# Second mixture: experts on 256 slots each, filled by 0/1 products, results fetched by indirect DMA

### Which function is being tuned?

```python
def _moe_ffn(x, wr, w1, b1, w2, b2):
    T, D = x.shape
    C = int(np.ceil(CAP_FRAC * T))                 # 0.25 * 1024 = 256
    logits = x @ wr
    ...                                            # m1, m2: first and second choice, one-hot
    loc1 = jnp.cumsum(m1, axis=0) - 1.0
    loc2 = jnp.cumsum(m2, axis=0) - 1.0 + m1.sum(0, keepdims=True)
    m1 = m1 * (loc1 < C)
    m2 = m2 * (loc2 < C)
    ...                                            # t1, t2: gates; s1, s2: slots; v1, v2: kept or not
    buf = jnp.zeros((N_EXPERTS, C, D), x.dtype)
    buf = buf.at[top1, s1].set(x, mode='drop')
    buf = buf.at[top2, s2].set(x, mode='drop')
    h = jax.nn.relu(jnp.einsum('ecd,edf->ecf', buf, w1) + b1[:, None, :])
    y = (jnp.einsum('ecf,efd->ecd', h, w2) + b2[:, None, :]) * (1.0 - MOE_TOKEN_DROPOUT)
    y1 = y[top1, jnp.minimum(s1, C - 1)]
    y2 = y[top2, jnp.minimum(s2, C - 1)]
    return (t1 * v1)[:, None] * y1 + (t2 * v2)[:, None] * y2
```

### What does the change do?

`gathered_experts` takes the place of `experts` in the second mixture. For each expert a 0/1 table (token by slot) is compared out of the slot numbers that `route` now keeps; eight matmuls with it put the expert's tokens into 256 slots; both products run on these 256 columns; the slots' results go to a table in HBM. When all are stored, GpSimd issues 16 indirect DMAs (8 tiles, two choices) that fetch for every token its two rows, and VectorE adds them, times their gates, to `X`. TensorE runs idle products (`stay_busy`) meanwhile. `z` for this mixture now lies in the buffer of `qT`. The semaphores from 116 to 123 are no longer in the pool that stages share.

```diff
-    c["slot_number"] = np.broadcast_to(np.arange(P) + 1.0, (P, P))
+    c["slot_number"] = np.broadcast_to(np.arange(2 * P) + 1.0, (P, 2 * P))
+    c["first_row128"] = np.broadcast_to(np.arange(16) * 128.0, (P, 16))
+    c["first_row256"] = np.broadcast_to(np.arange(8) * 256.0, (P, 8))
...
                 if places is not None:
-                    nc.vector.tensor_tensor(run[:, src, :, :], run[:, src, :, :], hot, ALU.mult)
-                    dve.drain()
-                    nc.vector.tensor_tensor(places[:, :, :], run[:, src, 0:TILES, :], run[:, src, TILES:n, :], ALU.add)
+                    numbers = run[:, src, :, :] if kept is None else kept[1][:, :, :]
+                    nc.vector.tensor_tensor(numbers, run[:, src, :, :], hot, ALU.mult)
+                    dve.drain()
+                    nc.vector.tensor_tensor(places[:, :, :], numbers[:, 0:TILES, :], numbers[:, TILES:n, :], ALU.add)
...
+        slots_out = {n: nc.dram_tensor(f"slots_out_{n}", (2 * TOKENS, D), F32).ap() for n in ("L2f_",)}
+        env.gathered = [top.enter_context(nc.semaphore(f"gathered{t}")) for t in range(TILES)]
...
                 else:
-                    route(env, gates, gatesT, zT, env.w(layer + "r"), n, capacity, eps, DROP)
-                    experts(env, X, Y, zT, gates, gatesT, dram[layer + "experts"], *rest, onto=onto)
+                    kept = env.sb(s, "best_two", [P, 2, TILES, n]), env.sb(s, "numbers", [P, 2 * TILES, n])
+                    route(env, gates, gatesT, zT, env.w(layer + "r"), n, capacity, eps, DROP, places, products, kept)
+                    gathered_experts(env, X, Y, onto, z, scale2, shift2, gates, gatesT, places, kept, capacity,
+                                     slots_out[layer], dram[layer + "experts"], *rest)
...
+def gathered_experts(env, X, Y, onto, z, scale, shift, gates, gatesT, places, kept, capacity, y_dram, dram, b2,
+                     n_experts, hidden, func, times=1, ahead=2):
+    nc = env.nc
+    env.stage()
+    PS = env.PS
+    n_f = hidden // P
+    cols = hidden + n_f * D + n_f
+    C = capacity
+    slot_tiles = C // P
+    gathered, all_back = env.gathered, times * 2 * LOADED
+    XIN, SLOTS_OUT, HIDDEN, B2, SPARE = 0, (1, 4), (2, 3), (5, 6), 7
+    chosen, numbers = kept
+    slots = [P, TILES, C]
+    full = [P, 2 * TILES, n_experts]
+    with ExitStack() as s:
+        wt = [env.sb(s, f"expert{i}", [P, cols]) for i in range(ahead)]
+        slot_of = [env.sb(s, f"slot_of{i}", slots) for i in range(2)]
+        xinT = env.sb(s, "slots_inT", [P, C])
+        h = env.sb(s, "hidden", [P, n_f, C])
+        y = [env.sb(s, f"slots_out{i}", [P, slot_tiles, D]) for i in range(2)]
+        back = env.sb(s, "back", [P, 2, TILES, D])
+        work = env.sb(s, "row_work", full)
+        row_sum = env.sb(s, "row_sum", [P, 2 * TILES])
+        row = env.sb(s, "row", [P, 2 * TILES], mybir.dt.uint32)
+        gate = env.sb(s, "gate_of_choice", [P, 2 * TILES])
+        names = ("b2_done", "slots_known", "rows_known", "xin_done", "xin_ready", "fc1_done", "hidden_ready", "fc2_done",
+                 "y_ready")
+        S = {n: env.sem(s, n) for n in names}
+        loaded = [env.sem(s, f"expert_loaded{i}") for i in range(ahead)]
+        kept_out = [env.sem(s, f"y_stored{i}") for i in range(2)]
+        norm = onto(s)
+        with nc.Block() as block:
+            @block.sync
+            def _(sp):
+                for e in range(ahead):
+                    sp.dma_start(wt[e][:, :], dram[e, :, :]).then_inc(loaded[e], 16)
+                for e in range(n_experts):
+                    x = e % 2
+                    sp.wait_ge(S["y_ready"], e + 1)
+                    sp.dma_start(y_dram[e * C:(e + 1) * C, :].rearrange("(s p) d -> p s d", p=P), y[x][:, :, :]
+                                 ).then_inc(kept_out[x], 16)
+                    if e + ahead < n_experts:
+                        sp.wait_ge(S["fc2_done"], e + 1)
+                        sp.dma_start(wt[e % ahead][:, :], dram[e + ahead, :, :]).then_inc(loaded[e % ahead], 16)
+            @block.tensor
+            def _(pe):
+                def dispatch(e):
+                    pe.wait_ge(S["slots_known"], e + 1)
+                    for t in range(TILES):
+                        last = nc.tensor.matmul(PS[:, XIN, 0:C], z[:, t, :], slot_of[e % 2][:, t, :],
+                                                start=t == 0, stop=t == TILES - 1)
+                    last.then_inc(S["xin_done"], 1)
+                for t in range(TILES):
+                    last = nc.tensor.matmul(PS[:, B2[t // 4], (t % 4) * P:(t % 4 + 1) * P],
+                                            gatesT[0:n_experts, t * P:(t + 1) * P], b2[0:n_experts],
+                                            start=True, stop=True)
+                last.then_inc(S["b2_done"], 1)
+                stay_busy(env, 6, SPARE)
+                dispatch(0)
+                for e in range(n_experts):
+                    x, w = e % 2, e % ahead
+                    pe.wait_ge(loaded[w], (e // ahead + 1) * LOADED)
+                    pe.wait_ge(S["xin_ready"], e + 1)
+                    for f in range(n_f):
+                        last = nc.tensor.matmul(PS[:, HIDDEN[f // 2], f % 2 * C:(f % 2 + 1) * C],
+                                                wt[w][:, f * P:(f + 1) * P], xinT[:, :], start=True, stop=True)
+                        if f % 2 == 1:
+                            last.then_inc(S["fc1_done"], 1)
+                    if e + 1 < n_experts:
+                        dispatch(e + 1)
+                    else:
+                        stay_busy(env, 4, SPARE)
+                    pe.wait_ge(S["hidden_ready"], e + 1)
+                    if e >= 2:
+                        pe.wait_ge(S["y_ready"], e - 1)
+                    for i in range(slot_tiles):
+                        for f in range(n_f):
+                            at = hidden + f * D
+                            last = nc.tensor.matmul(PS[:, SLOTS_OUT[x], i * D:(i + 1) * D], h[:, f, i * P:(i + 1) * P],
+                                                    wt[w][:, at:at + D], start=f == 0, stop=f == n_f - 1)
+                    last.then_inc(S["fc2_done"], 1)
+                stay_busy(env, 18, SPARE)
+                for t in range(TILES):
+                    pe.wait_ge(gathered[t], all_back)
+                    stay_busy(env, 5, SPARE)
+                norm.on_tensor(pe)
+            @block.scalar
+            def _(act):
+                for e in range(n_experts):
+                    act.wait_ge(S["xin_done"], e + 1)
+                    nc.scalar.activation(xinT[:, :], PS[:, XIN, 0:C], ACT.Identity, bias=shift, scale=scale
+                                         ).then_inc(S["xin_ready"], 1)
+                    for f in range(n_f):
+                        if f % 2 == 0:
+                            act.wait_ge(S["fc1_done"], 2 * e + f // 2 + 1)
+                        at = hidden + n_f * D + f
+                        nc.scalar.activation(h[:, f, :], PS[:, HIDDEN[f // 2], f % 2 * C:(f % 2 + 1) * C], func,
+                                             bias=wt[e % ahead][:, at:at + 1])
+                    act.drain()
+                    act.sem_inc(S["hidden_ready"], 1)
+                norm.on_scalar(act)
+            @block.vector
+            def _(dve):
+                def know_slots(e):
+                    nc.vector.tensor_tensor(slot_of[e % 2][:, :, :], places[:, :, e:e + 1].broadcast_to(slots),
+                                            over(env.c("slot_number")[:, 0:C], 1, slots), ALU.is_equal
+                                            ).then_inc(S["slots_known"], 1)
+                def know_rows():
+                    hot = chosen[:, :, :, :].rearrange("p n t e -> p (n t) e")
+                    nc.vector.tensor_tensor(work[:, :, :], numbers[:, :, :], over(env.c(f"first_row{C}"), 1, full), ALU.add)
+                    dve.drain()
+                    nc.vector.tensor_tensor(work[:, :, :], work[:, :, :], hot, ALU.mult)
+                    dve.drain()
+                    nc.vector.tensor_reduce(row_sum[:, :], work[:, :, :], AX.X, ALU.add)
+                    dve.drain()
+                    nc.vector.tensor_scalar(row[:, :], row_sum[:, :], -1.0, 0.0, ALU.add, ALU.max
+                                            ).then_inc(S["rows_known"], 1)
+                    for n in range(2):
+                        nc.vector.tensor_tensor(work[:, n * TILES:(n + 1) * TILES, :], chosen[:, n, :, :], gates[:, :, :],
+                                                ALU.mult)
+                    dve.drain()
+                    nc.vector.tensor_reduce(gate[:, :], work[:, :, :], AX.X, ALU.add)
+                know_slots(0)
+                know_slots(1)
+                nc.vector.tensor_tensor(X[:, :, :], X[:, :, :], Y[:, :, :], ALU.add)
+                dve.drain()
+                dve.wait_ge(S["b2_done"], 1)
+                nc.vector.tensor_tensor(X[:, :, :], X[:, :, :],
```

(55 more changed lines are left out.)

### Where does the old version spend its time?

One profiled execution on the slowest core, in us unless ns is written; L12 is line 12 of the kernel. 1 busy time (PEld: TensorE's weight loads), 2 busy tenths in 40 slices (PEclk: granted clock), 3 DMA queues, 4 the chain that ended last, 5 costly groups with the idle time before them and its releaser, 6 DMA issues. The chain is left out here.

```text
span 1382.2 us, 47870 instructions
## 1 busy us (share of the span) xinstructions
PE 1234.8 (89%) x20817; PEld 906.8 (66%) x20817; DVE 708.4 (51%) x2265; ACT 510.0 (37%) x1371; POOL 131.9 (10%) x217
## 2 busy tenths in 40 slices
PE   6989877999888899889999999999877899987789
PEld 3767554877657899756766666666455577744566
DVE  3776575888775555423443334444556321346534
ACT  2444343666554333442222222221344134333233
POOL 2121101121100143200000000000000000000000
PEclk8999898999999899999999999999998899987889
DMA  7000000000000222000000000000023010000011
GB/s 287 2 1 2 1 3 1 2 2 2 2 2 2 64 90 82 10 3 5 5 4 5 4 5 4 4 5 4 1 48 79 31 46 30 15 1 2 2 39 38
DMA packets 8769, 32.23 MB, mean 23 GB/s; under 512 B 1073, under 2 KB 3121, under 8 KB 8322
## 3 DMA queue, kind: packets, MB, share of 16 engines
q1 hardware_dynamic: 8578, 29.41, 6.6%
HBM read 28.88 MB, written 0.53 MB: 21 GB/s over the span
## 5 line engine op out<-in xcount | busy, mean ns | idle before, releaser
L2155 PE MATMUL banks<-projected_ctx,probsT_spread 128*4 128x128 f32 x4096 | 132.8, 272 | 0.0
L2141 PE MATMUL banks<-scored_ctxT,h_spread 128*4 128x257 f32 x2048 | 125.9, 380 | 1.3 <-DVE h_spread L2259 0.7
L1024 ACT ACTIVATE probs<-banks,minus_top 128x257 f32<-128x257 f32 x192 | 88.9, 474 | 79.8 <-DVE minus_top L1057 79.8
L1744 ACT ACTIVATE hidden<-banks,expert 128x512 f32<-128x512 f32 x96 | 66.0, 687 | 126.0 <-PE banks L1715 125.7
L1764 DVE SCALAR_TENSOR_TENSOR X<-banks,gate_col,X 128x128 f32<-128x128 f32 x128 | 44.8, 350 | 129.8 <-PE banks L1727 124.5
L2155 PEld LDWEIGHTS banks<-projected_ctx,probsT_spread 128*4 128x4 f32 x4096 | 100.5, 87 | 7.2 <-issue 5.4
L431 POOL TENSOR_TENSOR rstd<-var_eps,constants 128x4 f32<-128x4 f32 (+3 forms) x29 | 30.3, 1045 | 742.0 <-DVE var_eps L400 742.0
L1715 PE MATMUL banks<-zT,expert 128*128 128x512 f32 x192 | 91.2, 628 | 3.2 <-DVE X L1771 3.2
L1727 PEld LDWEIGHTS banks<-expert,hidden 128*128 128x128 f32 x768 | 88.3, 192 | 7.9 <-issue 7.9
L1727 PE MATMUL banks<-expert,hidden 128*128 128x128 f32 x768 | 88.3, 275 | 0.0
L2141 PEld LDWEIGHTS banks<-scored_ctxT,h_spread 128*4 128x4 f32 x2048 | 54.3, 87 | 46.8 <-issue 7.5
(11 more groups left out here) (332 smaller groups left out, 2340.5 us busy)
## 6 DMA issues: line engine op xcount, KB each, us to landing
expert<-L1f_experts_dram SPq DMA_DIRECT2D x16, 514.0 KB, 3.3
ctxT<-ctxT_dram SPq DMA_DIRECT2D x1, 4112.0 KB, 14.9
expert<-L2f_experts_dram SPq DMA_DIRECT2D x8, 514.0 KB, 3.4
ctx_rows<-ctx_rows_dram SPq DMA_DIRECT2D x8, 480.0 KB
weights<-weights_dram SPq DMA_DIRECT2D x1, 3809.0 KB, 23.4
expert<-L3f_experts_dram SPq DMA_DIRECT2D x8, 257.0 KB, 2.7
constants<-constants_dram SPq DMA_DIRECT2D x1, 530.0 KB, 5.4
X<-x_dram SPq DMA_DIRECT2D x1, 512.0 KB, 4.5
```

The costliest lines, as they stand in the source:

```text
L1024: nc.scalar.activation(probs[k % 2][:, c, 0:KEYS], PS[:, bank_of(k, c), 0:KEYS], ACT.Exp, bias=ntop[k % 2][:, c:c + 1], accum_out=total[k ...
L1744: nc.scalar.activation(h[x][:, f, half * BANK:(half + 1) * BANK], PS[:, u % 4, :], func, bias=wt[x][:, hidden + n_f * D + f:hidden + n_f * ...
L2141: last = nc.tensor.matmul(PS[32 * j:32 * j + HALF, SCORES[x], 0:KEYS], hbd[x][:, j, i, :], keysT[:, 8 * j + HALF * x + i, :], start=i == 0 ...
L2155: last = nc.tensor.matmul(PS[32 * j:32 * j + HALF, CTX[x], 0:D], pT[x][:, c, j, i, :], rows[:, 8 * j + HALF * x + i, c, :], start=n == 0, ...
```

### What were the times without the change?

| what | before |
|---|---|
| time, median of 3 runs | 1378.62 us (1377.96 to 1382.29) |
| the profiled execution's own time | 1383.97 us |
| its span | 1382.2 us |
| PE busy | 1234.8 us (89%) |
| DVE, ACT, POOL busy | 708.4, 510.0, 131.9 us |
| window 1091 to 1204 us (experts of the second mixture): PE, ACT, DVE busy | 112.70, 43.98, 21.56 us of 113.00 |
| granted TensorE clock in that window, share of full speed | 0.97 |

### Faster or slower?

The edit saved 2.3% of the run time.

| what | before | after |
|---|---|---|
| time, median | 1378.52 us (1377.96 to 1382.29) | 1346.45 us (1344.44 to 1351.26) |
| ratio, 95% interval | | 0.9767 (0.9734 to 0.9799) |
| span of the profiled execution | 1382.2 us | 1349.5 us |
| PE busy in it | 1234.8 us | 1188.9 us |

The kernel became 32.1 us faster (1378.52 - 1346.45). Measured a second time on another occasion, the changed kernel took 1348.64 us beside 1378.17 us, ratio 0.9792 (0.9758 to 0.9827).

What follows compares the result with a forecast made beforehand. The prediction took TensorE to bound the kernel where the change acts: 56 us off the expert loop, less 26 for the tail and 1.5 for small costs, about 28.5 us less. It predicted 1350 us, range 1337 to 1364.

Steps and rivals of the forecast that it cites:

- The main cause: Second mixture's expert loop: TensorE's columns are cut, so it takes about 59 us against 115; some 56 us leave.
- the fetch: Tail behind the expert loop: copy, store, 16 gathers and weighted sums lie whole on the path, adding about 26 us.
- the forecast's own bounds: The 16 gathers: little over one landing, 1.7 us, by overlap alone, or 27 us one after the other.
- The step that missed: Stage's end: the tail grows by about 26 us for the fetch; no growth of norm and hand-over was counted.
- The small term: Longer routing, larger constants and perhaps one more clearing of semaphores: a cost of 1 to 2 us.
- The forecast gain: Whole kernel: 56 - 26 - 1.5, about 28.5 us less.
- The feared way: Gathers on GpSimd: over 3.5 us each eats the whole gain; 4.2 us each gives about 1390 us; slower 0.04.

### Why was the prediction right?

The prediction said 1350 us, 1337 to 1364, faster; the kernel took 1346.45 us (1348.64 the second time) against 1378.5. The stage meant below is the second mixture's, from the router's first product to the first product of the cross-attention behind it.

**The main cause: half as many columns through TensorE.** The forecast was that TensorE bounds the expert loop, that its 8192 columns per expert become 4096 with the filling of the slots counted in, and that the loop goes from 115 to 59 us. It went from 115.30 to 59.02 us, TensorE busy 58.13 of them. With the columns of the kernel before halved alone (no slots, no gathers) the loop took 67.7 us, 47.6 less, and the kernel 1325.25 us, 52.3 less. That loop waits 0.78 us per expert for ScalarE; the changed loop, with as many columns, has the next expert's slots to fill in that time and no such wait. So the loop's gain of 56.3 us is the column count: 47.6 with the columns alone, and most of the rest is that wait (8 x 0.78 = 6.2). With the old experts put back into the changed kernel it took 1378.9 us: the other parts of the change bring no gain that can be told from noise.

**What took some half of it back: the fetch, whole on the path.** The forecast was 26 us: copy 0.5, store 2.3, sixteen gathers at 1.3, last landing 2, sums 0.7. Measured: 0.5, 2.7, 20.0 (16 x 1.25), 2.4, 0.8, together 26.4, against 0.4 before. With 8 gathers instead of 16, at the same 1.25 us, this stretch was 11.1 us shorter and the kernel took 1332.56 us. So GpSimd's issuing, one gather after the other, is the larger part of the tail, and the landings lie under it but for the last. That the issues do not overlap was right; that the price came within 0.05 us was luck, as no row priced a gather: by the forecast's own bounds, one landing of 1.7 us for all sixteen or 1.7 us for each, its sum would have come to about 1329 or 1357 us. The Trainium skill ("DMA: Bandwidth & Descriptors", "Anatomy of one DMA — SWDGE (gpsimd) path") gives a transfer from GpSimd a fixed 2.0 us plus its bytes over 436 GB/s, which makes an estimate of 2.15 us for 64 KB, and calls the generation of descriptors small. The landing here took a median of 2.6 us, and the issue of 128 rows 1.25 us, which sixteen times over is the larger part; the measurement decides. The Trainium skill ("Perfetto Trace Analysis", "DMA Instruction — SWDGE (GPSIMD)") says that such a record ends when the descriptors are written and not when the data is there. The trace agrees: the second gather's record ends at 1154.40, and the sums that need it start at 1156.03.

**The step that missed: what lies behind the last addition.** The sum took norm and hand-over as unchanged. They grew from 7.62 to 11.75 us, because the idle products ahead of the transposes start only when the last gather has landed; in the kernel before they ran under the last addition and statistics. TensorE had been busy 10.80 of the 22.40 us of the gathers, and 0.34 of the last 2 us before 1174, and from 1174 to 1180 the granted clock was 0.50 of full speed, the 1.2 GHz level, so that 23 idle products took 8.08 us and ended 3.3 us after VectorE had the normed tiles. With 8 gathers the clock stayed at 1.00 there, 22 of them took 4.91 us, and norm and hand-over 9.1 us. Without the norm's 18 of them the stage was 3.8 us shorter in one pair of traces and 0.9 us in another: the low clock then fell on the transposes, 2.49 us where they take 1.04. What made the clock fall was not tried.

**The small term.** The 1 to 2 us for routing, constants and semaphores were too much for the routing (+0.1 us) and can't be told apart for the rest: with the old experts put back the ratio was 1.0005 (0.9984 to 1.0025). The experts' start, ahead of the loop, grew by 0.7 us.

**Why the time was better than the stage.** The forecast gain was 28.5 us; the stage gained 25.3 us in the first trace and 27.0 in the second (142.73 to 115.75), the times 32.1 and 29.5. In the first traces 7.4 us lie outside the stage, most of them in places that move without the change: the cross-attention behind it took 36.0 and 39.9 us in two traces of the changed kernel, with granted clocks of 0.84 and 0.70, and the stage began 3.5 us earlier in the kernel before with halved columns than in the kernel before, though both are the same up to there. So it is luck that the time came out better than forecast where the stage fell 3.2 and 1.5 us short. What sets the clock there was not tried.

**The feared way.** That a gather costs over 3.5 us did not come near: 1.25 us. That limit leaves out the rest of the forecast's own sum: with copy, store, last landing, sums and the small term (7 us of the 56) the gain would be gone at 3.1 us per gather (49 / 16), and 4.2 us each would give about 1397 us, not the 1390 stated.

### What carries over to other kernels?

Where TensorE is busy all through a loop, count the columns of all its products, those of the sorting included: 8192 to 4096 per expert halved the loop, and the sorting of the next expert also filled the 0.78 us that the halved old loop waited for ScalarE in each expert. A fetch that must wait for the last store is paid in full, and its price is the issues of one engine, 16 x 1.25 us here, so fewer and larger gathers, or gathers that can start before the last expert, are what to try next; neither was tried here. When a stage gets a new wait at its end, look at what else was queued behind that point, such as idle products that used to be hidden.

### What did the runs show of the hardware?

- An indirect gather of 128 rows of 512 bytes occupied GpSimd for 0.94 us (1.20 the first) plus 0.30 us of issue, the same for 8 and for 16 of them, and with 16 of them landed 2.5 to 3.5 us after its issue.
- The time of 16 records followed their columns: 7.03 us with 512 columns each (the first product before), 3.62 us with 256 (the slots' filling), 1.95 us with 128 (the second product after), at granted clocks of 0.97 and 0.98 over the loops.
- The same stretch of the same program took 36.0 or 39.9 us, with 0.84 or 0.70 of the full clock granted. A difference of 4 us outside the changed stage, in one trace of each kernel, is no evidence for the change.
